# Two layers of cross-attention and an MLP: the first layer's context turned by the host, its row statistics sent through memory

## Chip, cores, metric

One core of one Trainium2 chip runs the whole program. The metric is the device time of one execution in microseconds, lower is better. TensorE (PE in the profile) does matmuls and transposes, VectorE (DVE), ScalarE (ACT) and GpSimd (POOL) the elementwise work, and SyncE (SP) issues every DMA.

## The reference

x is [16, 100, 512] and the context [16, 361, 512], all float32; 16 heads of 32. Layer 0 normalises the context, layer 1 normalises x.

```python
# layer 0
a = layer_norm(ctx, gamma, beta)
Q, K, V = x @ Wq.T, a @ Wk.T, a @ Wv.T              # split into 16 heads
attn = softmax(where(mask, Q @ K.T * 32**-0.5, -inf))
x = x + tanh(gate) * ((attn @ V) @ Wo.T)
# layer 1
y = layer_norm(x, ln1_w, ln1_b)
q, k, v = y @ q_w + q_b, ctx @ k_w + k_b, ctx @ v_w + v_b
x = x + (softmax(where(mask, q @ k.T * 32**-0.5, min)) @ v) @ cproj_w + cproj_b
# MLP
y = layer_norm(x, ln2_w, ln2_b)
return x + gelu(y @ fc_w + fc_b) @ proj_w + proj_b
```

## The kernel before

The two attention layers run as 32 slots, one for each batch element of each layer; slots 0 to 15 are layer 0. A slot has 16 steps, one for each head h. In step h TensorE makes the scores of head h (L747), some matmuls of projections, and the transposes of the probabilities p of head h-2 (L801). VectorE masks the scores and takes their row maximum (L582), and scales p of the head before by 1/sum (L642); ScalarE takes the exponential (L474) and moves transposed p out of PSUM (L532). Every engine runs its slot in a fixed order and waits on semaphores, so an instruction that waits holds everything behind it on its engine. Slots -2 and -1 are a prologue. In the code s is the present slot, n the next, m the one after it, z the one before.

While slot s computes attention, the projections of n are made: `WORK` lists them with their steps as {step: matmuls}. Each float32 operand is split into a high and a low part (`_hi`, `_lo`), and each product is three matmuls; `work` holds two PSUM banks. The projections of K and V need the next context transposed, with features on partitions (`cT_hi`, `cT_lo`), from step 8 of slot s on.

How layer 0 gets it: SP loads the context in rows, 121 partitions by 3 by 512 (`load_context`, L323), once the transposes of the previous one are done. VectorE takes row statistics in steps 10 to 12 and aggregates them in step 13 (L647, L650); GpSimd adds epsilon and raises to -0.5 (L431, L433); VectorE makes the shift in step 14 (L653); ScalarE scales and shifts the three blocks in place in steps 15, 0 and 1 (L466). In steps 3, 5, 6 and 7 (`T_AT`) TensorE transposes the four chunks of 128 features, three transposes each (L784); ScalarE applies gamma and beta and rounds to `cT_hi` (L519), VectorE the same to `c32` (L595), and GpSimd subtracts to `cT_lo` (L415). Layer 1 needs no statistics of the context: SP loads it already transposed by the host (L326), ScalarE and VectorE split it. There, x is normalised instead (L657 to L662, L440, L442) and transposed by TensorE (L768). All four biases of layer 1 that lie along rows are loaded in slot -1 (L284).

The high and low parts of K and Q are then stacked on 96 partitions by DMAs from SBUF to SBUF: `stack_k` for each group of 4 heads, three DMAs of 181 KB (L299), `stack_q`, three of 200 KB (L305). Scores of step 4g wait for k group g, those of step 0 for q as well. SP's order in a slot: x of m, k group 3 of s, mask of n, context of m, result of z, residual of s, q of n, k groups 0 to 2 of n. The last DMAs wait for work of late steps and are issued in the first steps of the next slot. The DMAs of SP go through one queue, spread over up to 16 engines.

After slot 31 the MLP runs in four groups of four batch elements; its first weights are loaded during the last slots.

## Time and profile before

| | |
|---|---|
| median of 3 runs | 1449.92 us (1447.14 to 1452.10) |
| profiled execution | 1447.84 us, span 1446.1 us |
| TensorE, weight loads | 1400.7 us (97%), 1222.3 us (85%) |
| VectorE, ScalarE | 906.7 us (63%), 882.2 us (61%) |
| GpSimd | 255.3 us (18%) |
| DMA, mean of 16 engines | 63.2% of the span, 163.77 MB |
| TensorE clock, mean granted | 0.990 |

The span reaches from the first to the last instruction; the execution's own time is a little longer. The busy times are of single engines and overlap. The attention layers end at about 1140 us, the MLP follows. "idle before <-releaser" in a row says how long the engine stood before the instruction, and what ended that. A granted clock of 1.00 is 2.4 GHz, 0.50 is 1.2 GHz. A row of a stretch (start:end) has, in this order: its length, the busy us of PE with the number of instructions, of PE's weight loads, DVE, ACT and POOL, then the granted clock, the mean busy share of the DMA engines, and GB/s. Packets of one DMA engine overlap, so the share can pass 1.

### The profile page before, as it was taken

To read this page: it belongs to the slowest core of one execution; us is meant where nothing else is said; L and a number is where in the kernel's file an instruction comes from. 1 tells how busy PE (TensorE), PEld (TensorE's weight loads), DVE (VectorE), ACT (ScalarE), POOL (GpSimd) and SP (SyncE) were. 2 spreads that over 40 slices of the span, in tenths; PEclk is the share of its full clock that TensorE was granted. 3 is DMA by queue.
4 is the path that set the end of the run, shared out by engine and by line. 5 is a ranking of instruction groups with operands and counts; after the bars stand their busy time and mean duration, and the time that the engine had idled before them with its cause. 6 is when DMAs were issued, how large, how long until landed. Compare 5 with 4: busy or idle time off the path is not lost. (4 is left out here: it accounts for less than half of the span.)

```text
span 1446.1 us, 32506 instructions
## 1 busy us (share of the span) xinstructions
PE 1400.7 (97%) x10624; PEld 1222.3 (85%) x10624; DVE 906.7 (63%) x2844; ACT 882.2 (61%) x2219; POOL 255.3 (18%) x291
## 2 busy tenths in 40 slices
PE   4899999999999999999999999999998899999998
PEld 3788888888888888788888888888887699999997
DVE  4677777777777777787777677777777554232311
ACT  4677777777776777676666666667666553232322
POOL 2222222222222222122212111111111101010100
PEclk9999999999999999999999999999999799999999
DMA  7877777777777778777777777778778250202010
GB/s 177 151 127 120 117 119 125 123 122 123 123 126 123 124 140 181 152 119 122 138 132 133 126 118 125 126 127 127 128 145 145 76 162 14 57 6 62 1 45 23
DMA packets 113630, 163.77 MB, mean 113 GB/s; under 512 B 14686, under 2 KB 86366, under 8 KB 113566
## 3 DMA queue, kind: packets, MB, share of 16 engines
q1 hardware_dynamic: 113566, 162.93, 63.2%
q8 instruction: 38, 0.62, 0.2%
q14 instruction: 26, 0.21, 0.1%
HBM read 62.23 MB, written 9.83 MB: 50 GB/s over the span
## 5 line engine op out<-in xcount | busy, mean ns | idle before, releaser
L474 ACT ACTIVATE p<-p,p_min 100x361 f32<-100x361 f32 x512 | 306.5, 599 | 200.1 <-DVE p_min L582 196.5
L582 DVE CUSTOM_DVE_ANT_0 p<-scores,mask_add 100x361 f32<-100x361 f32 x512 | 264.9, 517 | 9.1 <-PE scores L747 9.0
L801 PEld LDWEIGHTS turned<-ident,p 100*121 100x121 f32 x1536 | 224.2, 186 | 44.0 <-issue 13.8
L532 ACT COPY pT<-turned 121x300 f32<-121x300 f32 x512 | 208.4, 407 | 83.2 <-PE turned L801 82.0
L801 PE MATMUL turned<-ident,p 100*121 100x100 f32 x1536 | 252.7, 274 | 5.9 <-DVE p L642 5.1
L560 DVE RECIPROCAL p_rec<-p_sum 100x1 f32<-100x1 f32 x512 | 82.1, 160 | 261.1 <-PE scores L747 242.0
L642 DVE TENSOR_SCALAR p<-p,p_rec 100x361 f32<-100x361 f32 x512 | 241.7, 472 | 0.3
L747 PE MATMUL scores<-k_st,q_st 96*100 96x362 f32 x512 | 200.3, 391 | 3.1 <-DMA q_st<-qT_hi 2.4
L688 PE MATMUL work<-turned_hi,wk_hi 128*128 128x362 f32 x512 | 170.1, 332 | 1.3 <-POOL turned_lo L415 1.3
L688 PE MATMUL work<-turned_lo,wk_hi 128*128 128x362 f32 x512 | 169.5, 331 | 0.0
L688 PE MATMUL work<-turned_hi,wk_lo 128*128 128x362 f32 x512 | 168.5, 329 | 0.0
L688 PE MATMUL work<-wv_hi,turned_hi 128*121 128x512 f32 x384 | 153.1, 399 | 1.0 <-issue 1.0
L688 PE MATMUL work<-wv_lo,turned_hi 128*121 128x512 f32 x384 | 151.9, 396 | 0.0
L688 PE MATMUL work<-wv_hi,turned_lo 128*121 128x512 f32 x384 | 151.1, 393 | 0.0
L1029 ACT ACTIVATE h<-mlp_up,f_bias 128x400 f32<-128x400 f32 x64 | 38.1, 595 | 176.8 <-PE mlp_up L1098 176.5
L1064 DVE TENSOR_TENSOR h_lo<-h,h_hi 128x400 fp32r<-128x400 f32 x64 | 36.7, 573 | 171.1 <-ACT h_hi L1032 171.1
L415 POOL TENSOR_TENSOR turned_lo<-turned,turned_hi 128x363 fp32r<-128x363 f32 x64 | 68.9, 1078 | 291.2 <-DVE turned L595 291.2
L761 PEld LDWEIGHTS mixed<-pT,v 121*32 121x32 f32 x3072 | 65.2, 110 | 44.2 <-issue 25.1
L688 PEld LDWEIGHTS work<-turned_hi,wk_hi 128*128 128x128 f32 x512 | 97.4, 190 | 4.3 <-issue 1.3
L688 PEld LDWEIGHTS work<-turned_lo,wk_hi 128*128 128x128 f32 x512 | 97.9, 191 | 1.3
L688 PEld LDWEIGHTS work<-turned_hi,wk_lo 128*128 128x128 f32 x512 | 97.7, 191 | 0.0
L474 ACT ACTIVATION_READ_ACCUMULATOR p<-p,p_min 100x1 f32 x512 | 96.3, 188 | 0.0
(167 smaller groups left out, 2788.8 us busy)
## 6 DMA issues: line engine op xcount, KB each, us to landing
k_st<-kT_hi SPq DMA_DIRECT2D x256, 181.0 KB, 5.9
k_st<-kT_lo SPq DMA_DIRECT2D x128, 181.0 KB, 7.1
q_st<-qT_hi SPq DMA_DIRECT2D x64, 200.0 KB, 5.3
ctx_in<-in_ctx SPq DMA_DIRECT2D x16, 726.0 KB
ctx_in<-in_ctxT SPq DMA_DIRECT2D x16, 726.0 KB
q_st<-qT_lo SPq DMA_DIRECT2D x32, 200.0 KB, 5.1
hidden<-x_out SPq DMA_DIRECT2D x32, 200.0 KB
stage<-in_fc_w SPq DMA_DIRECT2D x8, 512.0 KB, 6.8
```

Source lines behind the costliest of these rows:

```text
L415: pool.tensor_tensor(cT_lo[:, c, 0:SP], c32[:, c % 2, 0:SP], cT_hi[:, c, 0:SP].bitcast(F32), ALU.subtract).then_inc(cT_done, 1)
L474: act.activation(p[:, h % 4, 0:S], p[:, h % 4, 0:S], ACT.Exp, bias=p_min[:, h % 4:h % 4 + 1], scale=-1.0, accum_out=p_sum[:, h % 4:h % 4 + ...
L532: act.copy(pT[:, g % 2, :, j, :], turned[0:KR, hh % 2, 0:KT * T].rearrange("p (k t) -> p k t", k=KT)).then_inc(pT_done, 1)
L560: dve.reciprocal(p_rec[:, hh % 4:hh % 4 + 1], p_sum[:, hh % 4:hh % 4 + 1]).then_inc(rec_done, 1)
L582: dve.tensor_tensor_reduce(out=p[:, h % 4, 0:S], in0=scores[0:T, h % 2, 0:S], in1=mask_add[:, s.odd, :], scale=-SCALE, scalar=BIG, op0=ALU ...
L642: dve.tensor_scalar(p[:, hh % 4, 0:S], p[:, hh % 4, 0:S], p_rec[:, hh % 4:hh % 4 + 1], None, ALU.mult).then_inc(p_done, 1)
L688: made = pe.matmul(out, *todo[i], start=i == 0, stop=i == len(todo) - 1)
L747: pe.matmul(scores[0:T, h % 2, 0:SE], q_st[:, s.odd, h % GH, h // GH, :], k_st[:, h, :], start=True, stop=True).then_inc(s_made, 1)
L761: last = pe.matmul(mixed[32 * j:32 * j + 32, g * T:(g + 1) * T], v32[:, y.odd, k, hd:hd + HD], pT[:, g % 2, k, j, :], start=k == 0, stop=k ...
L801: last = pe.transpose(turned[0:KR, hh % 2, k * T:(k + 1) * T], p[:, hh % 4, k * KR:(k + 1) * KR], ident[0:T, 0:T])
L1029: act.activation(h32[:, k % 2, :], up[:, k % 2, 0:N], ACT.Gelu_apprx_tanh, bias=m.f_bias[:, k:k + 1]).then_inc(gelu_done, 1)
L1064: dve.tensor_tensor(h_lo[:, k % 2, :], h32[:, k % 2, :], h_hi[:, k % 2, :].bitcast(F32), ALU.subtract).then_inc(h_done, 1)
```

## The change

The host's transposed context, so far used by layer 1, now serves layer 0 too, and TensorE transposes only the first one (slot 0's). Since features then lie on partitions, the rows' mean and standard deviation must lie along the free dimension, equal on all partitions. So the rows are loaded too, three slots ahead, for statistics only: VectorE takes them in steps 8 to 10, aggregates in step 11 and makes the shift in step 13; SP writes scale and shift of the 363 rows to a small tensor in memory (`write_stats`), and in the next slot reads them back broadcast to 128 partitions (`read_stats`). GpSimd multiplies and adds them onto the transposed context, 4 chunks of 363 columns at once (`normalise`), before ScalarE and VectorE apply gamma and beta. Contexts 1 to 3 have times of their own: the statistics of 1 are taken in slot -1, those of 2 in steps 1 to 4 and those of 3 in steps 11 to 14 of slot 0. The rows are asked for right behind x, at the start of a slot.

The room for the second context tensor comes from two places: the rows share their space with layer 1's four row-wise constants, which are now loaded in slot 13, and `kT_hi`, `kT_lo` hold three groups in place of four (group 3 reuses the place of group 0).

```diff
-CTX_STATS_AT, CTX_AGGR_AT, CTX_SHIFT_AT = {10: 0, 11: 1, 12: 2}, 13, 14
-CTX_SCALE_AT = {15: (0, 2), 0: (1, 1), 1: (2, 1)}
+STATS_AT = {-2: {0: (11, 14, 15)}, -1: {1: (11, 14, 15)}, 0: {2: (1, 4, 10), 3: (11, 14, 15)}}
+STATS_LEAD, STATS_STEPS = 3, (8, 11, 13)
+FIRST_CTX_SCALE_AT = {(-2, 15): 0, (-1, 0): 1, (-1, 1): 2}
+KB = 3
...
+def stats_in(s):
+    todo = [(Slot(at), steps) for at, steps in STATS_AT[s.at].items()] if s.at in STATS_AT else [(s.step(STATS_LEAD), STATS_STEPS)]
+    return [(q, steps) for q, steps in todo if q.real and q.layer == 0]
...
+        rows = sb("rows", [128, 4, D])
+        ln1_g, ln1_b, q_bias, o_bias = (rows[0:T, i, :] for i in range(4))
+        ctx_in = rows[0:KR, 0:KT, :]
...
+        ctx_cols = sb("ctx_cols", [128, C, SP])
+        ctx_stat = sb("ctx_stat", [128, 2, SP])
...
+            def load_rows(m):
+                if m.at == 1:
+                    sp.wait_ge(cT_made, C)
                 else:
+                    at_least(sp, ctx_stats, KT * m.n)
+                sp.dma_start(ctx_in, a["ctx"][bass.ds(m.b, 1), :, :, :].rearrange("o k p d -> p (o k) d")).then_inc(rows_loaded, 16)
+            def load_cols(n, m):
+                if n.layer == 1:
+                    sp.wait_ge(cT_done, C * (n.n + 1))
+                elif n.at > 0:
+                    sp.wait_ge(c32_done, C * (n.n + 1))
+                sp.dma_start(ctx_cols[:, :, :], a["ctxT"][bass.ds(m.b, 1), :, :, :].rearrange("o c p s -> p (o c) s")).then_inc(ctx_loaded, 16)
+            def write_stats(m):
+                sp.wait_ge(ctx_shift, m.n + 1)
+                sp.dma_start(stat_rows[m.odd, :, :].rearrange("w (k p) -> p w k", p=KR), ctx_rs_nm[:, :, :], allow_slow_non_contiguous=True).then_inc(stat_written, 16)
+            def read_stats(m):
+                sp.wait_ge(stat_written, 16 * m.n)
+                sp.dma_start(ctx_stat[:, :, :].rearrange("p w s -> p (w s)"),
+                             stat_rows[m.odd:m.odd + 1, :, :].rearrange("o w s -> o (w s)").broadcast_to([128, 2 * SP])).then_inc(stat_back, 16)
...
                 if s.at == -1:
                     weights(0, "v")
                     load_mask(n)
                     load_x(n, m)
-                    load_context(n, m)
+                    load_rows(m)
+                    load_cols(n, m)
                     for g in (0, 1):
                         stack_k(n, g)
                     stack_q(n)
+                    write_stats(m)
                     stack_k(n, 2)
+                    read_stats(m)
                     weights(0, "o")
-                    constants1()
+                    load_rows(Slot(2))
                     return
                 if m.real:
                     load_x(n, m)
+                for q, _ in stats_in(s):
+                    if q.at > 3:
+                        load_rows(q)
                 if s.real:
                     stack_k(s, G - 1)
                 if n.real:
                     load_mask(n)
+                if s.at == 0:
+                    write_stats(m)
+                    load_rows(Slot(3))
                 if m.real:
-                    load_context(n, m)
+                    load_cols(n, m)
+                if m.real and m.layer == 0:
+                    read_stats(m)
+                if s.at == 13:
+                    constants1()
...
                     stack_q(n)
-                    for g in range(G - 1):
+                    stack_k(n, 0)
+                    for q, _ in stats_in(s):
+                        if q.at > 3:
+                            write_stats(q)
+                    for g in range(1, G - 1):
                         stack_k(n, g)
+                if s.at == 0:
+                    write_stats(Slot(3))
...
+            def normalise(m):
+                pool.wait_ge(ctx_loaded, 16 * m.n)
+                pool.wait_ge(stat_back, 16 * m.n)
+                pool.tensor_tensor(ctx_cols[:, :, :], ctx_cols[:, :, :], ctx_stat[:, 0, :].unsqueeze(1).broadcast_to([128, C, SP]), ALU.mult).then_inc(ctx_times, 1)
+                pool.wait_ge(ctx_times, m.n)
+                pool.tensor_tensor(ctx_cols[:, :, :], ctx_cols[:, :, :], ctx_stat[:, 1, :].unsqueeze(1).broadcast_to([128, C, SP]), ALU.add).then_inc(ctx_normed, 1)
...
+                for q, _ in stats_in(s):
+                    row_stats(q)
+                if m.at >= 1 and m.layer == 0:
+                    normalise(m)
...
+                    for q, (stats_at, aggr_at, shift_at) in stats_in(s):
+                        if stats_at <= h < stats_at + KT:
+                            k = h - stats_at
+                            dve.wait_ge(rows_loaded, 16 * (q.n + 1))
+                            dve.bn_stats(ctx_st[:, k, :], ctx_in[:, k, :]).then_inc(ctx_stats, 1)
...
-                    for c in chunks_at(n, h) if n.layer == 0 else ():
+                    for c in chunks_at(n, h) if n.at == 0 else ():
                         if c == 0:
-                            pe.wait_ge(ctx_scaled, KT * (n.n + 1))
-                            at_least(pe, qT_done, n.n)
-                        elif n.at != 0:
-                            pe.wait_ge(c32_done, C * n.n + c)
+                            pe.wait_ge(ctx_scaled, KT)
```

## Rows read from the trace of the kernel before

**Rows 1.** The head of the page.
```profile
span 1446.1 us, 32506 instructions
```

**Rows 2.** Stretch of one slot of layer 0.
```profile
161.20:195.80 34.60, 34.60 (x287) 29.07 (x286) 25.20 (x86) 24.75 (x66) 7.70 (x10) 1.00 0.75 122
```

**Rows 3.** Timeline of VectorE: start, us, engine, line, operation.
```profile
160.41 0.68 DVE L614 COPY q<-work 100x512 f32<-100x512 f32 x1
...
195.00 0.68 DVE L614 COPY q<-work 100x512 f32<-100x512 f32 x1
```

**Rows 4.** Line L616 (q copy, layer 1): ns min/median/max, first and last start.
```profile
L616 DVE TENSOR_TENSOR q<-work,q_bias x16: 678/682/685, 578.0 to 1082.1; 100x512 f32<-100x512 f32 x16
```

**Rows 5.** Timeline of TensorE around the transposes of q.
```profile
167.49 0.51 PE L794 MATMUL side<-ident,q 100*128 100x100 f32 x4
167.83 0.48 PE L801 MATMUL turned<-ident,p 100*121 100x100 f32 x3
```

**Rows 6.** GpSimd's lines L415 and L440: ns min/median/max, first and last start.
```profile
L415 POOL TENSOR_TENSOR turned_lo<-turned,turned_hi x64: 951/1012/2191, 18.9 to 546.8; 128x363 fp32r<-128x363 f32 x64
...
L440 POOL TENSOR_TENSOR x_in<-x_in,ln_g x16: 1277/1284/1292, 551.8 to 1055.7; 100x512 f32<-100x512 f32 x16
```

**Rows 7.** Timeline of GpSimd and of VectorE in a slot of layer 1.
```profile
621.50 1.29 POOL L442 TENSOR_TENSOR x_in<-x_in,ln_b 100x512 f32<-100x512 f32 x1
...
621.77 1.22 DVE L642 TENSOR_SCALAR p<-p,p_rec 100x361 f32<-100x361 f32 x1
```

**Rows 8.** Timeline of a layer-0 slot, step 10 to its end, by engine.
```profile
169.52 0.40 DVE L642 TENSOR_SCALAR p<-p,p_rec 100x361 f32<-100x361 f32 x1
...
171.96 0.40 DVE L642 TENSOR_SCALAR p<-p,p_rec 100x361 f32<-100x361 f32 x1
...
175.91 0.41 DVE L642 TENSOR_SCALAR p<-p,p_rec 100x361 f32<-100x361 f32 x1
176.23 0.30 DVE L650 BATCH_NORM_AGGREGATE ctx_mv<-ctx_st 121x2 f32<-121x6 f32 x3
...
178.04 0.40 DVE L642 TENSOR_SCALAR p<-p,p_rec 100x361 f32<-100x361 f32 x1
...
176.85 0.46 PE L801 MATMUL turned<-ident,p 100*121 100x100 f32 x3
...
180.69 0.56 PE L801 MATMUL turned<-ident,p 100*121 100x100 f32 x3
...
176.88 0.86 POOL L433 TENSOR_TENSOR ctx_rs<-ctx_ve,minus_half 121x3 f32<-121x3 f32 x1
```

**Rows 9.** Stretches by DMA share and GB/s (the last two columns).
```profile
37.00:38.00 1.00, 1.00 (x6) 0.80 (x5) 0.16 (x1) 0.00 (x0) 0.50 (x1) 1.00 1.06 138
...
46.00:47.00 1.00, 1.00 (x8) 0.85 (x7) 1.00 (x5) 1.00 (x2) 0.00 (x0) 1.00 1.08 383
...
167.00:168.00 1.00, 1.00 (x10) 0.93 (x9) 0.34 (x2) 0.96 (x3) 0.92 (x2) 1.00 0.74 170
...
171.00:177.50 6.50, 6.50 (x60) 5.57 (x59) 4.56 (x19) 3.52 (x10) 0.81 (x2) 1.00 1.09 173
...
194.50:194.90 0.40, 0.40 (x3) 0.16 (x1) 0.40 (x3) 0.40 (x2) 0.00 (x0) 1.00 0.98 82
```

**Rows 10.** DMA issues of SP's queue: the stack of k group 1.
```profile
180.89 1.19 SPq L299 DMA_DIRECT2D k_st<-kT_hi  x2
```

**Rows 11.** Timeline of slot -1's end and slot 0, and a stretch with its clock.
```profile
37.53 0.16 DVE L653 SCALAR_TENSOR_TENSOR ctx_nm<-ctx_mv,ctx_rs 121x3 f32<-121x3 f32 x1 [1.25 <-POOL ctx_rs L433]
...
45.21 0.40 DVE L642 TENSOR_SCALAR p<-p,p_rec 100x361 f32<-100x361 f32 x1
...
40.90 0.62 PE L747 MATMUL scores<-k_st,q_st 96*100 96x362 f32 x1 [2.42 <-DMA q_st<-qT_hi]
48.38 0.46 PE L801 MATMUL turned<-ident,p 100*121 100x100 f32 x3
...
41.00:43.50 2.50, 2.50 (x9) 2.50 (x10) 0.54 (x2) 1.24 (x4) 0.00 (x0) 0.50 1.12 132
```

More of the change, by code:

```diff
@@ L427, in body @@
                         pool.tensor_tensor(half, half, half, ALU.add).then_inc(mask_ready, 1)
-                if m.real and m.layer == 0:
-                    pool.wait_ge(ctx_aggr, KT * (m.n + 1))
-                    pool.tensor_tensor(ctx_ve[:, :], ctx_mv[:, :, 1], eps[0:KR, :].broadcast_to([KR, KT]), ALU.add).then_inc(ctx_var, 1)
-                    pool.wait_ge(ctx_var, m.n + 1)
-                    pool.tensor_tensor(ctx_rs[:, :], ctx_ve[:, :], minus_half[0:KR, :].broadcast_to([KR, KT]), ALU.pow).then_inc(ctx_rstd, 1)
+                for q, _ in stats_in(s):
+                    row_stats(q)
+                if m.at >= 1 and m.layer == 0:
+                    normalise(m)
                 if m.real and m.layer == 1:
@@ L449, in body @@
                     pool.wait_ge(res_loaded, 16 * (s.n + 1))
-                    pool.tensor_tensor(res[:, :], res[:, :], o_bias[:, :], ALU.add).then_inc(res_ready, 1)
+                    pool.tensor_tensor(res[:, :], res[:, :], o_bias, ALU.add).then_inc(res_ready, 1)
             slots(pool, body)
@@ L509, in body @@
                     for c in chunks_at(n, h):
-                        if n.layer == 0:
-                            act.wait_ge(cT_made, C * n.n + c + 1)
+                        if n.at == 0:
+                            act.wait_ge(cT_made, c + 1)
+                        elif c == 0 and n.layer == 0:
+                            act.wait_ge(ctx_normed, n.n)
                         elif c == 0:
-                            act.wait_ge(ctx_loaded, 16 * (n.n + 1))
+                            act.wait_ge(ctx_loaded, 16 * n.n)
                         if c == 0:
@@ L532, in body @@
                         act.copy(pT[:, g % 2, :, j, :], turned[0:KR, hh % 2, 0:KT * T].rearrange("p (k t) -> p k t", k=KT)).then_inc(pT_done, 1)
-                    if h in CTX_SCALE_AT:
-                        k, ahead = CTX_SCALE_AT[h]
-                        if s.step(ahead).real and s.step(ahead).layer == 0:
-                            context_affine(s.step(ahead), k)
+                    if (s.at, h) in FIRST_CTX_SCALE_AT:
+                        context_affine(FIRST_CTX_SCALE_AT[s.at, h])
                     if (s.at, h) in FIRST_SPLIT_AT:
@@ L573, in body @@
                         at_least(dve, pT_made, H * s.n + h - 3)
-                    if m.real and m.layer == 0 and h == CTX_AGGR_AT:
-                        dve.wait_ge(ctx_stats, KT * (m.n + 1))
+                    for q, (_, aggr_at, _) in stats_in(s):
+                        if h == aggr_at:
+                            dve.wait_ge(ctx_stats, KT * (q.n + 1))
                     if m.real and m.layer == 1 and h == X_AGGR_AT:
@@ L787, in body @@
                         pe.wait_ge(q_done, n.n + 1)
-                        if n.layer == 0:
-                            pe.wait_ge(c32_done, C * n.n + C)
+                        if n.at == 0:
+                            pe.wait_ge(c32_done, C)
+                        elif n.layer == 0:
+                            pe.wait_ge(qT_done, n.n)
                         else:
```

79 lines of the change are left out of this document (40 added, 39 removed).

## The prediction, made before the change was run

> **What bounds the kernel now.** I read the head of the page first: the span is 1446.1 us [rows 1]. The change touches only the slots whose next context belongs to layer 0, so I went on to the busy times of one steady slot there. TensorE is busy 34.60 of 34.60 us, VectorE and ScalarE about 25, GpSimd 7.7, the DMA engines 0.75 of the time [rows 2]. The reader should see two things: TensorE has no gap, so each microsecond taken from it shortens the slot, and DMA comes next. The same q copy returns 34.59 us later in the next slot [rows 3]; in layer 1, (1082.1 - 578.0)/15 = 33.61 us separate two of them [rows 4]. On TensorE the layers differ in 12 context transposes (layer 0) against 4 transposes of x (layer 1).
>
> **What is removed.** Layer 1's four x transposes should cost what the four of q cost, 0.34 us until the next instruction [rows 5]. So the 12 context transposes cost 34.59 - 33.61 + 0.34 = 1.3 us; the small gaps around them may bring it to 1.5. I take 1.4, for the contexts 1 to 15: **-21.0 us** (-19.5 to -22.5). ScalarE's three affines in each slot go too; ScalarE has about 10 us to spare, so that is worth nothing. The scaling by gamma and beta now reads SBUF in place of PSUM, on engines with as much room: nothing.
>
> **What GpSimd gets, and who waits.** normalise is two tensor_tensor over 128 x 1452. 363 columns take 0.95 us and 512 take 1.28 [rows 6]; by the slope that is 3.4 us each, in proportion 3.6 to 3.8. I take 3.6. GpSimd has that time. What matters is VectorE: at 621.50 GpSimd began a 1.29 us instruction, and the softmax scaling (L642) that began at 621.77 took 1.22 us and ended 0.2 after it [rows 7]; others take 0.40 [rows 8]. The scaling waits out GpSimd's instruction. In the Trainium skill, "SBUF — State Buffer" (Who interferes with whom) says that the port pair which the two engines share is an exclusive lock, held for a whole instruction. The trace agrees (1.22 against 0.40 us); were it a shared bandwidth, the next term would be near 0.
>
> The place [rows 8]: the aggregation moves from step 13 (176.23) to step 11, behind the scaling of 171.96, thus to 172.3. From its start to the end of the power took 176.23 to 177.74, 1.5 us, so normalise starts at 173.85. Its multiply holds the scaling of 175.91 until 177.5 (done 177.7); the transposes of p lag by two steps, and this one is wanted in step 14: no stall. The addition runs from 177.65 to 181.25 and holds the scaling of 178.04 until 181.45. TensorE wants that p in step 15, at 180.69: 0.85 us late, with the semaphore. At 3.4 us an instruction it is 0.4, at 3.8 it is 1.25, at 4.2 it is 2.0. Slots 1 to 12 have it; in slot 13, with no row statistics ahead, the pair starts when its transfers land, and the same steps give 1.2. Sum 12 x 0.85 + 1.2 = **+11.4 us** (5 to 26). ScalarE wants the result in step 3 of the next slot, some 6 us after 181.3: covered.
>
> **The DMA queue.** Everything goes through one queue in order, so I price transfers by engine time [rows 9]. k stacks move 138 GB/s at a share of 1.06: one group, 556 KB, takes 4.0 us; q and a k group together, 1,170 KB at 173, take 6.8. A load on all 16 engines reaches 383 GB/s: the turned context (743 KB) 2.0 us, the broadcast statistics (128 x 2904 B) 1.0. The rows of a context lie on 121 partitions, and their load keeps a share of 0.74 busy at 170 GB/s: 4.5 us. A new slot on the busiest engines: three k groups 12.0, q with the fourth 6.8, x 0.5, rows 4.5, turned context 2.0, statistics 1.0, residual and store on ten engines 1.7, mask 0.5, in all 29.0 us; and the write of the statistics. That is 726 runs of 4 bytes, 66 for each of 11 engines, which this trace lacks. Its bounds: 0, and the k packet's 4.0/24 = 0.167 us, so 11 us. The nearest row is the mask, 361-byte rows, ten for each engine: behind the last k stack the rate falls to 82 GB/s for some 0.4 to 0.5 us [rows 9], 50 ns a packet. I take that, 3.3 us. The sum of 32.3 lies under the slot of 34.6 - 1.4 + 0.85 = 34.05, so in steady slots the queue costs nothing. The write stands ahead of the stack of k group 1 (issued 180.89 [rows 10], wanted in step 4, nearly 8 us on, 4.0 long): covered. From 5.0 us for the write (76 ns a packet) the queue sets the slot.
>
> **The start.** Here the requests come late. In slot -1, q lands at 40.90 and the shift of context 1 is there at 37.7 [rows 11]. SP now waits for that shift, writes the statistics (behind q on the engines: 39.8 to 43.1) and queues k group 2 (to 47.1). It waits for the write (44.1), and only then asks for the statistics (48.1), Wo (50.8) and the rows of context 2 (55.3, landed 56). VectorE reaches them in step 1 behind the scaling of 45.21, at 45.6, and all that is queued behind stands. TensorE misses the p of head 1 in step 3 (48.38, 48.1 without context transposes); from landing to that p VectorE needs 2.0 us, so 58.0: **+10 us** (7 to 12).
> Slot 0 in the times of the slot of [rows 8]: the shift of context 2 follows the scaling of 169.52, at 170.1. The write runs until 174.1, the rows of context 3 until 178.6, landed 179.2; VectorE wants them in step 11, at 172.3. TensorE misses p in step 13, at 176.85, and VectorE delivers it at 180.9: +4.1. Behind the rows stand the turned context, the statistics (asked for only when the write is back), the residual, q and k group 0: landed at 190.1. TensorE wants k group 0 at 181.0 + 4.1: +5.0 more, **+9.1 us** (6 to 12). Each of these two long waits lowers the clock: behind the present one of 2.42 us the granted clock was 0.50 from 41.0 to 43.5 [rows 11], a loss of 1.3: **+2.6**. Slot 0 was some 1.7 us longer than its followers, by waits around the context transposes: **-1.7**.
> Layer 1's constants leave slot -1 for slot 13, 40 packets ahead of q and k on ten engines: **+1** (0 to 3).
>
> **Sum:** -21.0 + 11.4 + 10 + 9.1 + 2.6 - 1.7 + 1 = +11.4 us on the profiled execution's 1447.84 (span 1446.1): 1459.2. The median of the runs is 2.1 higher, so **1461.3 us**.
>
> **Rivals.**
> 1. *Faster: the first loads come in time.* If reads from memory overtake the stacks (Wo ran at 383 GB/s where stacks run at 138), both waits of slot 0 are covered and the 10 + 9.1 + 2.6 go: 1439.6. Against it: the share stands above 1.0 during stacks, the engines are full. It decides where the rows of context 2 land before 46 and those of 3 before 175. Chance 0.17.
> 2. *The queue becomes the bound.* At 100 ns for a packet of 4 bytes the write takes 6.6, the slot's sum is 35.6, so 1.6 us more in each of 12 slots, and 3.3 more in each start wait: +26, 1487. For it: under 2 us of room. Against: the mask's packets. Chance 0.2.
> 3. *GpSimd's pair is slower.* At 4.2 us each, +14: 1475. For it: the repeated operand, which no row has. Chance 0.1.
> 4. *The lock costs nothing:* without the 11.4 us, 1450, no change. The pair would have to take under 3.2 us each, or start 0.9 us sooner. Chance 0.08.
>
> **Numbers.** The forecast holds 0.45, spread from 1452 to 1471. A measurement of this kernel tells apart about 0.3%, so faster means under 1445.6 and slower above 1454.3. Faster: rival 1, 0.17. Same: rival 4 and the low end of the forecast, 0.15. Slower: the rest, 0.68. The range runs from inside rival 1 to beyond rival 2, 1441 to 1498.
>
> **What would show it.** Layer-0 slots of about 34.0 us between q copies (33.2 without the lock, over 35 with the queue as bound). Two L642 instructions of about 2 and 3.5 us in each slot, beside GpSimd's pair. In slot 0, VectorE's statistics waiting for rows (10 and 7 us), TensorE waiting for p and then for k_st, granted clock 0.5 behind. DMA share near 0.95 in layer 0; layer 1 and the MLP unchanged. I am wrong if the rows of contexts 2 and 3 land in time, or if k_st or q_st is waited for in every slot.

## The result, and the profile after

The changed kernel takes **1492.62 us** (median of 4 runs, 1491.95 to 1504.36) against 1449.07: a ratio of **1.0321**, 95% interval 1.028 to 1.0362 (taken over all runs; the two medians alone give 1.030). It is slower, by 43.5 us where 11.4 were forecast. The profiled execution has a span of 1490.3 us against 1446.1.

The head of the page after, the stretch of one slot (columns as in [rows 2]), and the q copy of layer 1, which answers to [rows 4]:

```profile
span 1490.3 us, 32240 instructions
```

```profile
402.18:437.03 34.85, 33.91 (x274) 28.14 (x273) 28.64 (x86) 22.81 (x63) 13.72 (x11) 1.00 0.88 153
```

```profile
L686 DVE TENSOR_TENSOR q<-work,rows x16: 676/684/685, 621.6 to 1125.3; 100x512 f32<-100x512 f32 x16
```

TensorE has 274 instructions in a slot for 287, but 33.91 us of work in 34.85, where it had no gap; GpSimd went from 7.7 to 13.7 us, and the DMA share from 0.75 to 0.88. Layer 1 is as it was ((1125.3 - 621.6)/15 = 33.58 us). So I cut the span by three q copies: the third (context 2), the fifteenth, the end.

```
                         3rd q copy   mean of 12 slots   15th to the end
before                       91.2          34.62              939.5
after                       121.3          35.04              948.5
forecast difference         +18.6          -0.55 each         -0.6
measured difference         +30.1          +0.42 each         +9.0
```

The terms of the forecast are sorted into these columns; all three are too low: by 11.5, 11.7 and 9.6 us. The start scatters: where an edit leaves everything ahead of the third q copy alone it comes at 121.3 (the changed kernel) to 124.8 (constants late, below), so 3 us there are not clear of noise.

**The start.** The timelines of SP's queue (first seven rows), TensorE (four), VectorE (three) and GpSimd (two):

```profile
39.66 0.33 SPq L350 DMA_DIRECT2D ctx_stat_rows<-ctx_rs_nm  x1
...
48.00 0.34 SPq L355 DMA_DIRECT2D ctx_stat<-ctx_stat_rows  x1
48.38 0.95 SPq L303 DMA_DIRECT2D y<-in_w0o  x2
49.38 0.85 SPq L337 DMA_DIRECT2D rows<-in_ctx  x1
...
81.49 0.32 SPq L350 DMA_DIRECT2D ctx_stat_rows<-ctx_rs_nm  x1
81.85 0.51 SPq L337 DMA_DIRECT2D rows<-in_ctx  x1
...
88.29 0.36 SPq L355 DMA_DIRECT2D ctx_stat<-ctx_stat_rows  x1
...
42.91 0.41 PE L817 MATMUL scores<-k_st,q_st 96*100 96x362 f32 x1 [2.46 <-DMA q_st<-qT_hi]
62.32 0.93 PE L870 MATMUL turned<-ident,p 100*121 100x100 f32 x3 [13.38 <-DVE p L712]
...
95.67 0.93 PE L870 MATMUL turned<-ident,p 100*121 100x100 f32 x3 [7.39 <-DVE p L712]
106.01 0.42 PE L817 MATMUL scores<-k_st,q_st 96*100 96x362 f32 x1 [4.14 <-DMA k_st<-kT_lo]
...
39.47 0.16 DVE L723 SCALAR_TENSOR_TENSOR ctx_rs_nm<-ctx_mv,ctx_rs_nm 121x3 f32<-121x3 f32 x1 [1.25 <-POOL ctx_rs_nm L465]
60.31 0.69 DVE L717 BATCH_NORM_STATS2 ctx_st<-rows 121x6 f32<-121x512 f32 x1 [14.03 <-DMA rows<-in_ctx]
94.10 0.69 DVE L717 BATCH_NORM_STATS2 ctx_st<-rows 121x6 f32<-121x512 f32 x1 [10.81 <-DMA rows<-in_ctx]
...
53.65 3.00 POOL L471 TENSOR_TENSOR ctx_cols<-ctx_cols,ctx_stat 128x1452 f32<-128x1452 f32 x1 [14.22 <-DMA ctx_stat<-ctx_stat_rows]
56.73 3.00 POOL L473 TENSOR_TENSOR ctx_cols<-ctx_cols,ctx_stat 128x1452 f32<-128x1452 f32 x1
```

The waits are those foretold, and longer. The write is issued at 39.66 and lets SP go on at 48.00: 8.3 us, and 6.8 the second time. Two things for slot 0 come at the same moment: the rows of context 2 (60.31) and context 1 as GpSimd has normalised it (59.7). What the queue did meanwhile, and what the write itself is on the engines (last two columns share and GB/s):

```profile
44.50:49.00 4.50, 4.44 (x23) 3.45 (x21) 1.42 (x5) 1.71 (x6) 0.00 (x0) 1.00 0.55 37
84.00:89.00 5.00, 4.28 (x24) 3.58 (x22) 0.00 (x0) 0.41 (x1) 0.00 (x0) 1.00 0.57 49
...
421.75:422.50 0.75, 0.71 (x11) 0.39 (x3) 0.22 (x3) 0.75 (x4) 0.00 (x0) 1.00 0.50 4
```

The 726 runs of 4 bytes pass in 0.75 us, alone, at 421.75: 0.50 x 16 x 0.75 = 6.0 us of engine time, 8 ns each and not the 50 that I took. But behind them the queue moves 37 and 49 GB/s for 4.5 and 5 us. In the first stretch it held the stack of k group 2 (stacks went at 138 in [rows 9]), and nothing more was asked for until the write was back at 48.00; in the second it held rows and turned context (loads went at 170 and 383 there). The engines were no more than 0.55 and 0.57 busy, yet moved per busy time about half the bytes of a stack (37/0.55 = 67 against 138/1.06 = 130) and a third of those of the rows (49/0.57 = 86 against 170/0.74 = 230).

**A steady slot.** The timelines of GpSimd, VectorE and TensorE:

```profile
414.81 3.08 POOL L471 TENSOR_TENSOR ctx_cols<-ctx_cols,ctx_stat 128x1452 f32<-128x1452 f32 x1
417.97 3.03 POOL L473 TENSOR_TENSOR ctx_cols<-ctx_cols,ctx_stat 128x1452 f32<-128x1452 f32 x1
...
416.90 1.19 DVE L712 TENSOR_SCALAR p<-p,p_rec 100x361 f32<-100x361 f32 x1
418.02 3.00 DVE L723 SCALAR_TENSOR_TENSOR ctx_rs_nm<-ctx_mv,ctx_rs_nm 121x3 f32<-121x3 f32 x1
...
422.91 0.53 DVE L677 TENSOR_TENSOR kT_lo<-work,kT_hi 128x362 fp32r<-128x362 f32 x1
...
422.90 0.40 PE L817 MATMUL scores<-k_st,q_st 96*100 96x362 f32 x1 [0.44 <-DMA k_st<-kT_lo]
423.50 0.43 PE L758 MATMUL work<-turned_hi,wk_hi 128*128 128x362 f32 x1 [0.19 <-DVE kT_lo L677]
...
434.81 0.56 PE L870 MATMUL turned<-ident,p 100*121 100x100 f32 x3 [0.31 <-DVE p L712]
```

The multiply holds the scaling (1.19 us, others 0.40) with no harm, as forecast. The addition holds the shift, 121 x 3 elements: 3.00 us and not the 0.16 of [rows 11]. It is so in all twelve slots (line, with busy us, mean ns, idle before):

```profile
L723 DVE SCALAR_TENSOR_TENSOR ctx_rs_nm<-ctx_mv,ctx_rs_nm 121x3 f32<-121x3 f32 x12 | 36.0, 3003 | 0.0
```

VectorE is late by that, with it kT_lo and the bank that TensorE wants. And k group 0 lands at the very step that wants it, in two slots 1.8 to 1.9 us behind it; those are the slots of 35.8 and 35.9 us. Over the twelve slots TensorE waited 14.1 us: 5.6 for that stack, 4.7 for kT_lo, 3.6 for the p of the row at 434.81.

**The end.** In slot 13 layer 1's constants stand ahead of k group 0, and TensorE waits (a row of its timeline); "issue" stands here for the same wait on the stack:

```profile
566.80 0.38 PE L817 MATMUL scores<-k_st,q_st 96*100 96x362 f32 x1 [4.29 <-issue]
```

Behind that wait the granted clock averaged 0.66 from 567 to 572, and 0.72 from 604 to 610 behind a like one in the next slot; from the third to the fifteenth q copy it was 1.00.

### The profile page after: what moved, and what is told of

Read it like the earlier page. It is cut to its first block and busy times, and to the rows that moved or that the text cites. A ratio compares the mean times of both kernels' runs of the same rounds, so it can differ in the third digit from the quotient of the medians.

```text
span 1490.3 us, 32240 instructions
## 1 busy us (share of the span) xinstructions
PE 1399.5 (94%) x10444; PEld 1217.3 (82%) x10444; DVE 949.4 (64%) x2844; ACT 853.8 (57%) x2174; POOL 347.6 (23%) x321
## 5 line engine op out<-in xcount | busy, mean ns | idle before, releaser
L870 PEld LDWEIGHTS turned<-ident,p 100*121 100x121 f32 x1536 | 228.5, 188 | 83.6 <-DVE p L712 48.3
L870 PE MATMUL turned<-ident,p 100*121 100x100 f32 x1536 | 256.9, 277 | 32.2 <-DVE p L712 31.3
L712 DVE TENSOR_SCALAR p<-p,p_rec 100x361 f32<-100x361 f32 x512 | 260.6, 509 | 0.3
L486 POOL TENSOR_TENSOR mask_add<-mask,minus_one 100x361 f32<-100x361 uint8 x32 | 26.7, 834 | 387.5 <-DMA mask<-in_mask 387.5
L758 PEld LDWEIGHTS work<-turned_hi,wk_hi 128*128 128x128 f32 x512 | 99.3, 194 | 10.7 <-DVE kT_lo L677 6.8
L817 PEld LDWEIGHTS scores<-k_st,q_st 96*100 96x100 f32 x512 | 87.4, 171 | 22.1 <-issue 17.9
```

The lines of the kernel that those rows point to most:

```text
L712: dve.tensor_scalar(p[:, hh % 4, 0:S], p[:, hh % 4, 0:S], p_rec[:, hh % 4:hh % 4 + 1], None, ALU.mult).then_inc(p_done, 1)
L758: made = pe.matmul(out, *todo[i], start=i == 0, stop=i == len(todo) - 1)
L817: pe.matmul(scores[0:T, h % 2, 0:SE], q_st[:, s.odd, h % GH, h // GH, :], k_st[:, h, :], start=True, stop=True).then_inc(s_made, 1)
L870: last = pe.transpose(turned[0:KR, hh % 2, k * T:(k + 1) * T], p[:, hh % 4, k * KR:(k + 1) * KR], ident[0:T, 0:T])
```

## The experiments

All are edits of the changed kernel. Wherever the read of the statistics is moved to the slot's start (from "queue only" on, but not in "both ends"), SP also waits, in the middle of the stack of k group 2, until GpSimd has used the previous statistics; the cuts of the diffs leave this out. The table gives medians in us, the ratio to the kernel before with its 95% interval, and the three parts of the profiled run.

```
edit                      median   ratio                    3rd    slot   end
changed kernel            1492.62  1.0321 (1.028-1.0362)    121.3  35.04  948.5
order of the start        1490.79  1.0270 (1.0222-1.0318)   118.5  35.38  949.0
24-byte runs              1486.69  1.0245 (1.0207-1.0283)   117.0  34.92  948.6
no pair                   1491.83  1.0273 (1.023-1.0317)    122.0  34.68  952.7
pair in 8                 1497.86  1.0328 (1.0289-1.0367)   122.9  34.73  949.3
a third of the rows       1503.35  1.0370 (1.0337-1.0403)   124.2  35.61  948.3
constants late            1496.68  1.0345 (1.0315-1.0374)   124.8  35.13  947.7
cols behind k0            1536.06  1.0597 (1.0575-1.062)    123.2  38.53  949.4
 same, no pair            1511.23  1.0424 (1.0405-1.0444)   122.1  36.99  945.8
 same, strided 24-byte    1551.25  1.0693 (1.0647-1.0739)   118.8  40.27  944.9
 same, plain 24-byte      1515.56  1.0463 (1.0445-1.048)    116.5  37.53  942.4
queue only                1482.77  1.0222 (1.0203-1.0242)   120.8  34.94  940.7
both ends                 1530.02  1.0557 (1.0525-1.0588)   116.8  38.75  942.6
 + queue                  1524.64  1.0500 (1.0466-1.0534)   117.4  38.73  942.0
 + queue + pair in 8      1463.72  1.0091 (1.0061-1.0122)   117.5  33.71  939.9
by chunk                  1455.26  1.0022 (1.0005-1.0038)   104.9  34.03  937.8
 + late statistics        1455.57  1.0036 (1.0017-1.0056)   104.9  34.15  939.2
 + slot 0's order         1464.24  1.0089 (1.0061-1.0118)   100.2  34.94  939.0
 4-byte runs              1470.09  1.0121 (1.0093-1.0149)   114.7  34.70  939.7
```

**Order of the start.**
```diff
-write_stats(m); stack_k(n, 2); read_stats(m); weights(0, "o"); load_rows(Slot(2))
+load_rows(Slot(2)); write_stats(m); stack_k(n, 2); weights(0, "o"); read_stats(m)
 # slot 0: load_rows(Slot(3)) ahead of write_stats(m), read_stats(m) behind stack_k(n, 0)
```


> The requests of slots -1 and 0 in another order: the rows of context 2 are asked for ahead of the write of context 1's statistics and not behind its return, Wo ahead of the read of the statistics; in slot 0 the rows of context 3 ahead of the write, the read of the statistics behind the stack of k group 0. Theory A (the start loses its time by requests that come late): rows of context 2 landed by about 47 us and not 60.3, TensorE's waits of 13.4, 7.4 and 4.1 us together under 8, the first three distances between q copies (38.05, 50.65 us) shorter by 15 to 20 us in sum, time about 1474 to 1479. Theory B (the transfers behind the write are slow whatever their order, since the 4-byte write slows the memory): rows in front of the write escape it, but the write, the statistics and the turned context behind it do not, so 5 to 10 us come back, 1483 to 1488. Neither changes the 34.85 us of a steady slot.

The rows came 8.6 us sooner (51.74) and only 2.8 us came back, against 15 to 20 by theory A and 5 to 10 by theory B. TensorE's wait of 13.38 us became 4.26 and, at 67.93, 7.44: the statistics, read behind Wo, let GpSimd start the pair at 60.26 only. In slot 0 the wait of 7.39 us for p went, and that for k group 0 grew from 4.14 to 9.06. Late rows had covered the late context 1.

**24-byte runs.** One run for each partition; the bytes come back in another order.
```diff
-stat_rows[m.odd].rearrange("w (k p) -> p w k", p=KR)
+stat_rows[m.odd].rearrange("w (k p) -> (w k p)", p=KR).rearrange("(p w k) -> p w k", w=2, k=KT)
```


> The statistics are written as 121 runs of 24 bytes, one for each partition, and not as 726 runs of 4; the read is as it was, so it brings back the same bytes in another order and the output is not the reference's. Theory B (the 4-byte write is slow in memory and slows reads near it): the write comes back in about 2 to 3 us and not 8.3 and 6.8; the stretch from 84 to 89 us, which moved 13 to 98 GB/s at a share of 0.3 to 0.9, moves over 150; the start is 8 to 12 us shorter, time 1480 to 1485. Theory A (only the order matters): return after 6 to 8 us still, start within 2 us, time within 3 us of 1492.6. The steady slot stays at 34.85 us in both, since nothing waits there for the write.

SP goes on after 3.7 us, and the stretch behind the second write is what theory B said:

```profile
82.00:87.00 5.00, 4.20 (x24) 3.50 (x22) 0.00 (x0) 0.33 (x1) 0.00 (x0) 1.00 0.98 203
```

203 GB/s for 49. The start gave back 4.3 us, half of the least that theory B had said; the waits were now 8.12, 3.78 and 5.53 us, against 10, 4.1 and 5.0 in the forecast. In the twelve slots the waits for k group 0 fell from 5.6 us to one of 1.2, with nothing changed but the form of the write.

**No pair, and the pair in 8.**
```diff
-pool.tensor_tensor(ctx_cols, ctx_cols, times, ALU.mult); ...; pool.tensor_tensor(ctx_cols, ctx_cols, plus, ALU.add)
+# no pair: the same two on one element
+# in 8: for c in range(C): mult of ctx_cols[:, c]; then for c in range(C): wait, add of ctx_cols[:, c]
```


> GpSimd's multiply and addition over 128 x 1452 are left out (one element in their place); all waits and transfers stay, the output is not the reference's. Theory L (GpSimd's pair holds VectorE through the lock: the row shift, 3.00 us, the scaling of p, and by them kT_lo and the scores): the slot falls from 34.85 to 33.2 to 33.4 us, slots 1 to 13 give back 19 to 22 us, time 1470 to 1474. Theory Q (the DMA queue is full, k_st comes late by itself): the wait for k_st at step 0 stays, the slot is 33.9 or more, time 1480 or more. The start stays as it was in both.

> The same arithmetic as the pair, by one chunk of 363 columns at a time: eight GpSimd instructions of about 0.8 us for two of 3.05. Theory L: VectorE waits at most one of them, the shift is over in under 1 us and not 3.00, slot 33.3 to 33.9 us, time 1476 to 1484. Theory Q: slot 34.6 or more, time within 3 us of 1492.6. If VectorE has to wait for each of the eight in turn while they follow each other without a gap, the gain is under half of the one without the pair.

Slots of 34.68 and 34.73 us: both slots lie where theory Q had them, and theory L is out as the only cause. Without the lock the waits for kT_lo are gone, and k group 0 is waited for instead, 7 and 10 times in these slots (7.7 and 10.5 us; in the changed kernel 5 times, 5.6 us). Lock and stack hide each other; the repair of the queue alone, below, shows the other half of this.

**A third of the rows**, from context 4 on.
```diff
-sp.dma_start(ctx_in, a["ctx"][b, :, :, :])
+sp.dma_start(ctx_in[:, 0, :], a["ctx"][b, 0:1, :, :])
```


> From context 4 on the load of the rows fetches one of the three blocks of 121 rows, 242 KB and not 726; the statistics of the other two are stale and the output is not the reference's. Everything else stays, the lock too. Theory Q (the DMA queue is full, so the stack of k group 0 lands after its step): 3.0 us of engine time leave each slot, the wait for k_st at step 0 (0.44 to 1.93 us) is gone, and the longer slots of 35.75 and 35.89 us with it; slot 34.0 to 34.5 us by the lock that is left, 6 to 12 us less in slots 1 to 12, time 1480 to 1487. Theory L (the lock makes the slot, the queue is only near): 34.8 us, within 3 us of 1492.6.

A miss: not faster but slower, though nothing was added. The load isn't in the queue when k group 0 is, so its volume can't matter there. It shows what does, in its slot of 40.15 us (stretches, SP's queue, TensorE):

```profile
214.00:216.00 2.00, 0.22 (x3) 0.05 (x1) 1.38 (x5) 1.88 (x7) 0.00 (x0) 1.00 0.36 5
```

```profile
212.80 0.30 SPq L353 DMA_DIRECT2D ctx_stat_rows<-ctx_rs_nm  x1
...
218.18 0.62 PE L820 MATMUL scores<-k_st,q_st 96*100 96x362 f32 x1 [3.96 <-DMA k_st<-kT_lo]
```

k group 0's bytes were nearly all through by 214; then came hardly more than the write's (5 GB/s), issued at 212.80 while the stack was still moving; and the stack counted as landed near 218. Where the write catches its tail, k group 0 is late by the write's aftermath; the 24-byte runs, which took most of these waits away, agree. Why it was hit harder in this run (9.6 us in the twelve slots) is open; 2.9 us of the loss lie in the start, which the edit does not touch.

**Constants late**, at the end of slot 13.
```diff
-if s.at == 13: constants1()                        # ahead of q and k group 0
 if s.at == 13: weights(1, "q")                     # behind the k stacks
+    constants1()
```


> The four constants of layer 1 are asked for at the end of slot 13, behind the stacks and the first weights of layer 1, and not ahead of q and k group 0. If they made k group 0 late in slot 13 (TensorE's wait of 4.29 us at 566.80 and 3 us at the lower clock), the distance of 40.17 us between the q copies at 541.8 and 582.0 falls to 34.8 to 35.5 and the time by 4 to 6 us, 1487 to 1489. Rival: that wait comes from the weights and stacks that crowd the end of layer 0 in the kernel before too; then it moves to the next slot and the time stays within 2 us of 1492.6.

Slot 13 fell from 40.17 to 34.32 us, as expected, and the next rose from 39.60 to 44.59: the x of layer 1 now stood behind them, and VectorE waited 5.8 us for it. Neither theory's time (1487 to 1489, or within 2 us of 1492.6): the cost moved with the transfers.

**Turned context and statistics behind k group 0**, four forms.
```diff
-load_cols(n, m); read_stats(m); ...; stack_q(n); stack_k(n, 0); write_stats(q)
+...; stack_q(n); stack_k(n, 0); load_cols(n, m); read_stats(m); write_stats(q)
```


> In slots 1 to 13 the turned context and the broadcast statistics, 1,106 KB, are asked for behind q and the stack of k group 0 and not ahead of them; nothing else. Theory Q: k group 0 lands 2.5 to 3 us sooner, TensorE's wait at step 0 is gone in all these slots; what is left is the lock, so 34.0 to 34.3 us a slot, 8 to 12 us less, time 1481 to 1485. The pair on GpSimd starts some 6 us later and holds other work of VectorE, so the stall may come at kT_lo or at p of the next slot. Theory L: 34.8 us as before.

> The reordering of the run beside it, and GpSimd's pair left out as well (output not the reference's). Without it alone the slot was 34.68 us on average, since the wait for k_st grew from 0.44 to 1.23 us as the lock's stalls went. If queue order and lock are two causes that hide each other, both gone give 33.2 to 33.5 us a slot, 18 to 22 us less than 1492.6, thus 1471 to 1475, and the difference to the run beside it (0.6 to 1.0 us a slot) is the price of the lock. If the queue is full whatever the order (its sum is the slot's length), the slot stays at 34.2 or more.

> The order that cost 43 us more (turned context and statistics behind the stack of k group 0), but with the statistics written as 121 runs of 24 bytes; GpSimd reads them back through a strided view, so the output is the reference's. Theory B (a write of 4-byte runs slows every transfer behind it for some 5 us; in that order it ran ahead of the stack of k group 1, which moved at 59 to 104 GB/s and not 140): slots fall from 37 to 39 us to 34 to 35.5, time 1485 to 1500. Theory A (that order is bad by itself: the pair starts 4 to 6 us later and holds VectorE where TensorE needs it): slots stay over 36.5 us, time over 1515.

> The order that cost 43 us (turned context and statistics behind k group 0) with 24-byte runs written, read in plain order, so the pair takes 3.05 us twice as in the changed kernel (output not the reference's): the earlier run of this order with 24-byte runs had a pair of 4.05 us twice through its strided view, and so told nothing. Theory B (the 4-byte write slows what stands behind it): slots of 34.0 to 35.5 us and not 37 to 39.5. Rival (the pair, begun 5 us later, holds VectorE at the start of the slot): still 36 us or more. If both, between.

The repair for k group 0 cost 3.5 us a slot. The write now stood directly ahead of the stack of k group 1. A stretch with that stack in it, of the first form and of the one with plain 24-byte runs:

```profile
420.00:424.00 4.00, 2.35 (x34) 1.60 (x32) 4.00 (x2) 0.97 (x4) 3.92 (x2) 1.00 1.14 76
```

```profile
404.00:410.00 6.00, 4.01 (x42) 2.72 (x40) 6.00 (x6) 1.96 (x7) 5.88 (x2) 1.00 1.12 134
```

76 GB/s against 134: transfers from SBUF to SBUF crawl behind the 4-byte write too. But taking the write's form away gives 1.0 us a slot (38.53 to 37.53), and taking the pair away 1.5 (38.53 to 36.99). What is left in each shows that these two hide each other as well. Without the pair TensorE waits in each of the twelve slots for k group 1 (27.5 us in sum); with the pair and 24-byte runs it waits once for that (3.1 us) and 22 times for p (31.7 us). The first row is of the form without the pair, the others of the first form:

```profile
412.69 0.40 PE L820 MATMUL scores<-k_st,q_st 96*100 96x362 f32 x1 [2.38 <-DMA k_st<-kT_lo]
...
425.91 0.93 PE L873 MATMUL turned<-ident,p 100*121 100x100 f32 x3 [3.56 <-DVE p L715]
426.00:432.00 6.00, 6.00 (x18) 4.81 (x19) 4.78 (x15) 4.21 (x11) 1.18 (x1) 0.50 0.99 175
```

The last of these rows shows the other part of the price: behind the wait the granted clock is 0.50, where it had been 1.00. The stretches from the third to the fifteenth q copy, of the changed kernel, the first form, the one without the pair and the one with plain 24-byte runs:

```profile
121.29:541.82 420.53, 405.75 (x3266) 337.26 (x3265) 342.32 (x1021) 273.60 (x745) 164.58 (x132) 1.00 0.87 153
123.18:585.54 462.36, 419.55 (x3266) 349.54 (x3265) 347.08 (x1021) 275.25 (x745) 168.43 (x132) 0.96 0.82 140
122.09:566.01 443.92, 416.42 (x3263) 349.10 (x3262) 297.85 (x1021) 281.65 (x745) 100.77 (x132) 0.96 0.85 145
116.50:566.75 450.25, 415.45 (x3266) 346.30 (x3265) 352.03 (x1022) 275.56 (x745) 169.02 (x132) 0.97 0.84 142
```

TensorE does the same matmuls in all four. Of the 41.8 us that the first form is longer, it stands still for 28.0 more and is busy for 13.8 more, at a clock of 0.96 for 1.00: 2.3 and 1.2 us a slot. No run has neither pair nor 4-byte write in this order. The strided form says nothing of the write, since its pair is slower (below).

**Queue only.** The statistics are read at the slot's start, the residual loaded behind k group 0.
```diff
+load_mask(n); read_stats(m)
-load_res(s); stack_q(n); stack_k(n, 0)
+stack_q(n); stack_k(n, 0); load_res(s)
```


> The changed kernel with the queue's repair alone: in slots 1 to 13 the read of the statistics stands at the slot's start and the residual behind k group 0; pair, write and both ends as they were. Theory: lock and queue hide each other. The lock's repair alone gave 34.73 us a slot, both 33.65; the queue's alone should give 34.85 with no longer slots among them (mean over 12 was 35.04), 2 to 4 us less, time 1488 to 1491. If the queue was the cause by itself, it gives 34.2 or less and 1482.

As expected in the slot: 34.94 us, and no wait for k_st in the twelve, but 12 for kT_lo (8.4 us). The time fell by more, 10 us, to where the other theory had it, but by another way: the same move repaired slot 13 (34.40 us, constants still ahead).

**Both ends; with queue and lock.** Rows ahead of the writes, strided 24-byte runs, statistics of context 2 in steps 6 to 8, constants in slot 14 behind x.
```diff
-STATS_AT = {..., 0: {2: (1, 4, 10), ...}}
+STATS_AT = {..., 0: {2: (6, 9, 10), ...}}
+if s.at == 14: constants1()                        # behind load_mask(n)
```


> Repairs of the start and the end alone: 24-byte runs; the rows of contexts 2 and 3 asked for ahead of the writes; the statistics of context 2 taken in steps 6 to 8 of slot 0 and not 1 to 3; layer 1's constants asked for early in slot 14. If late requests and the slow stretch behind the write are what the start costs, VectorE waits for rows under 3 us in all and TensorE's waits of 25 us there shrink to under 6: the first three distances (32.6, 38.05 and 50.65 us) add up to 98 to 104 and not 121.3; slots 13 and 14 (40.17 + 39.60) to 73 to 76; time 1463 to 1472. If the load is too much for the queue in slots -1 and 0 whatever the order, the three add up to over 110, time over 1478. Steady slots 34.85 us in both.

> The same, but with the pair in two instructions: the queue's repair without the lock's. Then the shift waits out the addition and kT_lo and p are late as before: 34.85 us a slot without the occasional longer ones (35.75 and 35.89), 0 to 3 us less than the run with the ends alone, time 1462 to 1470. If the lock is worth nothing once the queue is repaired, it equals the run with eight.

> The run beside it, and in slots 1 to 12 both repairs of the steady slot: GpSimd's pair in eight instructions of about 0.8 us, and less queued ahead of k group 0 (the statistics are read at the slot's start, the residual behind k group 0). If lock and queue hide each other, as the runs without the pair say, only both together give 33.4 to 33.9 us a slot: 12 to 17 us less than the run beside it, time 1448 to 1458. If another limit stands behind them, the slot stays over 34.3.

The lines of GpSimd's addition, of the second and third of these (busy us, mean ns, idle before):

```profile
L481 POOL TENSOR_TENSOR ctx_cols<-ctx_cols,ctx_stat 128x1452 f32<-128x1452 f32 x15 | 60.3, 4017 | 1.2
```

```profile
L483 POOL TENSOR_TENSOR ctx_cols<-ctx_cols,ctx_stat 128x363 f32<-128x363 f32 x60 | 70.4, 1208 | 0.0
```

Both large forms miss: read with a stride of 24 bytes, the operand makes each instruction 4.0 us for 3.03, and then the slot is 38.7. In eight instructions of 1.2 us, though 9.6 us in all, the slot is 33.71: both causes gone. The start barely moved, since the statistics were read behind Wo again. The twelve slots of "queue only", of the second and of the third of these:

```profile
120.79:540.14 419.35, 405.50 (x3266) 337.10 (x3265) 343.30 (x1022) 273.10 (x745) 165.72 (x132) 1.00 0.91 154
117.41:582.17 464.76, 428.51 (x3268) 359.18 (x3267) 363.89 (x1022) 274.03 (x745) 189.18 (x132) 0.94 0.83 139
117.51:522.04 404.53, 400.74 (x3266) 336.51 (x3265) 319.36 (x1021) 274.30 (x745) 202.75 (x204) 1.00 0.94 160
```

So 2 us more for the two instructions cost 3.8 a slot: TensorE stands still for 1.9 us more, near what the pair is longer, and its matmuls take 1.9 us more, at a clock of 0.94 on average for 1.00. The order of the start and the form of the write differ from "queue only" too, but the third form, with 33.71, shares them.

**By chunk.** On top of that last form, with the statistics of context 2 in steps 1 to 3 again: the read ahead of Wo; strided 24-byte runs for contexts 1 and 2 alone; multiply and add chunk by chunk, ScalarE waits for its chunk.
```diff
+for c in range(C):
+    mult of ctx_cols[:, c]; pool.wait_ge(ctx_times, C * (m.n - 1) + c + 1); add of ctx_cols[:, c]
-act.wait_ge(ctx_normed, n.n)
+act.wait_ge(ctx_normed, C * (n.n - 1) + c + 1)
```


> Start, slot and end repaired together, the start by what the last runs showed: the statistics of contexts 1 and 2 written in 24-byte runs (4-byte runs from context 3 on, read in their plain order); rows of context 2 asked for ahead of the write, the read of the statistics ahead of Wo; GpSimd's pair by chunk (multiply and add chunk 0, then chunk 1 ...), and ScalarE waits for its own chunk, so context 1 is usable after two instructions and not eight. Theory C (the start waits for two things that hide each other: the rows of context 2, and the normalised context 1, which is the write, the read and the pair in a row): TensorE's one wait in slot 0 falls from 13.4 to 4 to 8 us, the first three distances add up to 105 to 109 and not 121.3, steady slots 33.6, time 1449 to 1456. Theory A (only the rows of context 2 matter): the wait falls under 3 us, three distances 100 to 104, time 1444 to 1449.

> The same, and the statistics of context 2 taken in steps 6 to 8 of slot 0 and not in 1 to 3. Theory C: the wait for rows is gone and only the normalised context 1 is waited for; 1 to 3 us less than the run beside it if the rows still were the last to come, 0 to 4 us more if they were not, since the write for context 2 then goes out later.

The start is 104.9, where theory C had 105 to 109, and the time 1455.26: 37 us under the changed kernel, 0.2% above the one before. VectorE's wait for rows (1.84 us) vanished in the second form and nothing else moved: TensorE's long wait ended at 58.72 and 58.71. Context 1 sets it. One slot of the first form, against [rows 2]:

```profile
412.28:445.94 33.66, 33.36 (x274) 28.04 (x273) 26.16 (x86) 22.81 (x63) 14.66 (x17) 1.00 0.93 155
```

**Slot 0's order**, on top of it: turned context 2 and residual behind k group 0.
```diff
-load_cols(n, m); load_res(s); stack_q(n); stack_k(n, 0)
+stack_q(n); stack_k(n, 0); load_cols(n, m); load_res(s)
```


> The repaired kernel (by chunk), and in slot 0 the turned context 2 and the residual are asked for behind k group 0 and not ahead of it. TensorE's wait of 3.93 us for k_st at the start of slot 1 should fall under 1.5 us, if the 1.5 to 3 us of engine time ahead of k group 0 made it; then slot 1 is 34.5 to 36 us and not 37.69, and the time 2 to 4 us under that kernel's: the ratio to the kernel before 0.998 to 1.001. Rival: k group 0 waits for the rows of context 3 and the write, which still stand ahead; then the gain is under 1 us.

The wait for k_st fell to 0.44 us and slot 1 rose to 41.35: other stacks came late (1.77, 0.61), then p (4.93). A miss: 9 us slower, where 2 to 4 less were expected. In later slots k group 1 was waited for too, up to 1.54 us, where the order is that of "by chunk".

**4-byte runs in the repaired kernel**, the form of the write alone.
```diff
-24-byte runs if 0 < m.at < 3 else 4-byte runs
+4-byte runs
```


> The repaired kernel (by chunk) with 4-byte runs for contexts 1 and 2 too, read in plain order: this prices the write's form alone where all else is repaired. Theory B (a write of 4-byte runs is followed by some 5 us in which everything moves at a third of its rate): context 1 is normalised 4 to 5 us later, so the three first distances grow from 104.9 to 110 to 116 and the time by 5 to 10 us. If the form of the write costs only its own 0.8 us on the engines, and the plain view gives 2 us back on GpSimd, the time is within 2 us.

More than expected: 1470.09 against 1455.26. In the profiled runs (spans 1470.8 and 1451.0) 9.9 us of the difference lie ahead of the third q copy and 8.0 in the twelve slots. Of these, 3.8 lie in the last ten, whose writes are the same in both kernels: k group 1 comes late there by up to 1.0 us, which in "by chunk" it hardly did (two waits, 0.5 us). Why is open, and so the repair of the steady slot has little to spare. The same stretch with 4-byte and with 24-byte runs (with 4-byte runs SP waits for the write until 53.88):

```profile
49.00:57.00 8.00, 5.64 (x22) 3.97 (x20) 4.60 (x15) 2.14 (x6) 0.00 (x0) 0.79 0.61 32
```

```profile
49.00:57.00 8.00, 4.49 (x23) 2.93 (x21) 4.39 (x16) 2.95 (x8) 3.10 (x3) 1.00 0.97 259
```

Context 1's pair begins at 60.26 and not at 53.82.

## Why the prediction was wrong

The sign was right, and the range held the time; the size was out by 32 us.

1. **What bounds, and the transposes.** The bound was read rightly; the -1.4 was mis-sized. The best slots without the pair, with no wait for a stack, take 33.72 us, 0.9 under 34.60. They have one new wait, 0.31 us for a p whose scaling is held by GpSimd's instruction that makes cT_lo (a row like that of 434.81 above).
2. **GpSimd's pair.** Its length was mis-sized, 3.05 us and not 3.6; that exclusive hold is what the trace shows. The step that failed is the list of what is held: I followed the scalings of p and left out the shift, whose new step, 13, lies inside the addition. It took 3.00 us instead of 0.16. The late p of step 15, from which the +11.4 was added up, did not come: TensorE waited for no p there, no scaling in these slots took over 1.25 us (3.5 was foretold for one), and the wait was for kT_lo, behind the shift. "SBUF — State Buffer" (Who interferes with whom) of the Trainium skill says that a VectorE instruction with two SBUF inputs contends with a GpSimd instruction that reads SBUF; the 121 x 3 shift agrees, and it takes the lock's full length whatever its own size.
3. **The DMA queue, "costs nothing in steady slots".** This step failed in its method: I held the sum over a slot (32.3 us) against the slot's length. What counts is what stands ahead of k group 0 when it is wanted, and what is issued on its tail. The lower price of the write (0.75 us) did not help. Rival 2 named the queue, with 1.6 us a slot, but by a write of 6.6 us on the engines, which is not what happened. The waits for k_st were 5.6 us over twelve slots, and 1.2 with 24-byte runs, so most of them came from the slow stretch behind the write, for which the forecast had no term.
4. **The start, +18.6 forecast, +30.1 measured.** The place was right, rows asked for too late; the step that failed is "it waits for the write (44.1)". The runs showed a write that returns after 8.3 us and 6.8, and slow transfers behind it. With 24-byte runs the three waits were 8.12, 3.78 and 5.53, near the 10, 4.1 and 5.0 forecast. I also left out that context 1 must be written, read and normalised before slot 0 can use it; at 59.7 it was as late as the rows. The clock's fall to 0.50 behind each long wait came as forecast (from 52 to 68 us, and again from 93 to 99). By an estimate, TensorE's busy time times the missing share of the clock, it cost 6.8 us in the start against 3.1 in the kernel before: +3.7 where +2.6 was put.
5. **Constants in slot 13, +1.** Mis-sized: TensorE waited 4.29 us there, the slot took 5.6 us more than in the kernel before, and the next 2.8 more. The forecast had no term for the clock here; by the same estimate it took 3.4 of these us.

Of the measured 44.2 us of span, the by-chunk form gives back 39.3: 16.4 in the start, 12.2 in the twelve slots, 10.7 at the end.

## What to carry to other kernels

Price a stall by walking every instruction of the other engine through the locked stretch, small ones first, and a queue by what stands ahead of each wanted transfer, not by its sum. When two causes hide each other, repairing one shows little (34.73 and 34.94 us a slot from 35.04) and both show all (33.71); so an edit that brings nothing doesn't acquit its cause. Look at the granted clock as well as at the waits: with the pair of 4.0 us instructions it doubled what the longer wait cost. A round trip through memory costs its whole latency once at the start, wherever a pipeline has nothing to cover it.

## What the hardware showed that I had not expected

- A write of 726 runs of 4 bytes leaves the engines in 0.75 us, and for 4 to 8 us behind it the queue moves 32 to 49 GB/s, in part because SP waits for it (76 for a stack within SBUF, with the queue full). With the same bytes in 121 runs of 24 the same stretches have 203 and 259 GB/s. "DMA: Bandwidth & Descriptors" (Specifications) of the Trainium skill puts the smallest transfer at line rate at 512 B, and says that below it the engine reads, modifies and writes. By that rule both forms are slow themselves, and the trace agrees for the 4-byte one (4 GB/s at 421.75); but only behind that one do the runs here show the slow stretch.
- A transfer can count as landed some 4 us after its bytes are through, when such a write was issued on its tail (214 and 218.18).
- Behind a wait of 3.56 us for p TensorE's granted clock was 0.50 from 426 to 432, and over the twelve slots of the four forms shown with waits of 1.98 us and more it averaged 0.94 to 0.97; the changed kernel's twelve, with waits up to 1.93 us, kept 1.00.
- GpSimd's tensor_tensor over 128 x 1452 takes 3.0 to 3.1 us with a repeated operand, and 4.0 with that operand read at a stride of 24 bytes.
